# Sorting edges beside the first products: two ranking steps in a product round, and the list stage folded in

## The edit

The one-hot tables and the histogram move behind the start of the products; the twelve weight blocks are split in three parts of four, the last two during the second round. The ranking steps start in round 10 and run two to a round of a product tile, so that they end after round 51; `tile_histogram`, `look_up`, `ranks` and `one_hots` themselves are unchanged. From round 53 on the list of sorted edges is read, turned, spread and compared in pieces beside the remaining products, and `list_edges` is gone. The splits of W2, W3 and W4 move to GpSimd in the message stage: W2 in its first tiles, the two others in its last.

```diff
+def in_rounds(eng, rounds, loop, unroll, one_round):
+
+
+    first, last = loop
+    assert first % unroll == 0 and (last - first) % unroll == 0
+    for i in range(first):
+        one_round(i, i % unroll)
+    with eng.Fori(0, (last - first) // unroll, 1) as turn:
+        step = turn * unroll + first
+        for u in range(unroll):
+            one_round(step + u, u)
+    for i in range(last, rounds):
+        one_round(i, i % unroll)
...
-    def use(self, st):
-
-        self.w_in = st.sb(self.name + "_in", [P, self.blocks, D])
+    def use(self, st, w_in=None):
+
+        self.w_in = w_in or st.sb(self.name + "_in", [P, self.blocks, D])
...
-    def fill(dve):
-        for k in range(w.shape[1]):
+    def fill(dve, blocks=range(w.shape[1])):
+        for k in blocks:
...
-        HU = 13
-        assert NT <= P and SR * SC == E and (SC - 2) % HU == 0
+        assert NT <= P and SR * SC == E and SC % 8 == 0
+        PAIRS, LAG, LIST = SC // 2, 10, 53
+        LOOP = (24, 48)
...
-                load_weights(sp, weights, [(w[:, 0:2 * KC, :], W1[0:2 * D, :]), (w[:, 2 * KC:, :], W3[0:D, :])])
-                sp.dma_start(bias[0][:, :], row_of_all(b1)).then_inc(weights, 16)
-                sp.dma_start(bias[2][:, :], row_of_all(b3)).then_inc(weights, 16)
+                load_weights(sp, weights[0], [(w[:, 0:KC, :], W1[0:D, :])])
+                sp.wait_ge(zeroed, 2)
+                sp.dma_start(xt[0][:, :], rows(x, 0)).then_inc(x_in[0], 16)
+                load_weights(sp, weights[1], [(w[:, KC:2 * KC, :], W1[D:2 * D, :])])
+                sp.dma_start(xt[1][:, :], rows(x, 1)).then_inc(x_in[1], 16)
+                load_weights(sp, weights[2], [(w[:, 2 * KC:, :], W3[0:D, :])])
+                sp.dma_start(bias[0][:, :], row_of_all(b1)).then_inc(bias_in, 16)
+                sp.dma_start(bias[2][:, :], row_of_all(b3)).then_inc(bias_in, 16)
                 sp.dma_start(rec[:, :, 2:], attr.rearrange("(p t) d -> p t d", t=SC)).then_inc(attr_in, 16)
                 sp.wait_ge(packed, 2)
                 sp.dma_start(sorted_edges[E:NSORT, :], padding[:, :]).then_inc(padded, 16)
-                sp.wait_ge(zeroed, 2)
...
-                over_tiles(sp, NT, 4, (0, load), (2, store))
+                def list_on_sync():
+
+                    sp.wait_ge(padded, 16)
+                    for s in range(4):
+                        sp.wait_ge(scattered[s], 16 * SC // 4)
+                    sp.dma_start(lst[:, :, :], sorted_edges[:, 0:2].rearrange("(t p) c -> p t c", p=P),
+                                 allow_slow_non_contiguous=True).then_inc(read, 16)
+                    yield from pause(3)
+                    sp.wait_ge(key_rows_made, 1)
+                    sp.dma_start(edge_keys, key_rows[:, :]).then_inc(keys_stored, 16)
+                    yield
+                    sp.wait_ge(keys_stored, 16)
+                    for n, t in enumerate(range(0, NET, CHUNK)):
+                        size = min(CHUNK, NET - t)
+                        wait(sp, same_made, n - 1)
+                        sp.dma_start(key_part[n % 2][:, 0:size, :],
+                                     bass.AP(tensor=edge_keys.tensor, offset=edge_keys.offset + t * P,
+                                             ap=[[0, P], [P, size], [1, P]])).then_inc(spread[n % 2], 16)
+                        if n > 0:
+                            yield from pause(2)
+
+                listing = list_on_sync()
+
+                def one_round(i, s):
+                    if not isinstance(i, int) or 2 <= i < NT:
+                        load(i, s)
+                    if not isinstance(i, int) or 2 <= i < NT + 2:
+                        store(i - 2, (s - 2) % 4)
+                    if isinstance(i, int) and i >= LIST:
+                        next(listing, None)
+
+                in_rounds(sp, NT + 2, LOOP, 4, one_round)
...
-                dve.wait_ge(weights, 64)
-                fill_w(dve)
...
+                def prepare():
+
+                    nc.vector.tensor_tensor(hi_all[:, :, :], hi_f[:, :].unsqueeze(2).to_broadcast([SR, SC, NT]),
+                                            c["count"][0:SR, 0:NT].unsqueeze(1).to_broadcast([SR, SC, NT]),
+                                            ALU.is_equal).then_inc(hot, 1)
+                    yield
+                    for t in range(0, SC, SC // 2):
+                        nc.vector.tensor_tensor(lo_all[:, t:t + SC // 2, :],
+                                                lo_f[:, t:t + SC // 2].unsqueeze(2).to_broadcast([SR, SC // 2, P]),
+                                                c["count"][0:SR, :].unsqueeze(1).to_broadcast([SR, SC // 2, P]),
+                                                ALU.is_equal).then_inc(hot, 1)
+                        yield
...
+                    yield
+                    dve.wait_ge(hist, 1)
+                    nc.vector.tensor_copy(deg[:, :], p_tile[:, 0:NT]).then_inc(prefix, 1)
...
+                    yield from pause(2)
+                    dve.wait_ge(end_sum, 1)
+                    nc.vector.tensor_copy(ends[:, :], p_look[:, 0:NT]).then_inc(based, 1)
...
+                    yield from pause(2)
+                    dve.wait_ge(first_t, 1)
+                    nc.vector.tensor_copy(count[0][:, :], p_tile[0:NT, P:2 * P]).then_inc(counted, 1)
...
-                over_tiles(dve, SC, 4, (1, first_tiles(NT, rest)), (2, first_tiles(NT, lambda t, s: evacuate(0, t, s))),
-                           (1, ranks), (0, one_hots), (2, first_tiles(NT, lambda t, s: evacuate(2, t, s))))
...
+                    yield from pause(2)
+                    dve.wait_ge(read, 16)
+                    nc.vector.tensor_copy(c["keys"][:, 0:NET], lst[:, :, 1]).then_inc(keyed, 1)
...
+                    yield from pause(3)
+                    for n, t in enumerate(range(0, NET, CHUNK)):
+                        size = min(CHUNK, NET - t)
+                        dve.wait_ge(spread[n % 2], 16 * (n // 2 + 1))
+                        nc.vector.tensor_copy(firsts[:, t:t + size], key_part[n % 2][:, 0:size, 0]).then_inc(join, 1)
+                        nc.vector.tensor_tensor(c["same"][:, t:t + size, :], key_part[n % 2][:, 0:size, :],
+                                                c["keys"][:, t:t + size].unsqueeze(2).to_broadcast([P, size, P]),
+                                                ALU.is_equal).then_inc(same_made, 1)
+                        yield from pause(2)
...
+                preparing, listing = prepare(), list_on_dve()
+                dve.wait_ge(weights[0], 16)
+                fill_w(dve, range(0, KC))
+
+                def one_round(i, s):
+                    some = not isinstance(i, int)
+                    if some or 1 <= i <= NT:
+                        rest(i - 1, (s - 1) % 4)
+                    if not some and i == 1:
+                        for n in range(1, NPROD):
+                            dve.wait_ge(weights[n], 16)
+                            fill_w(dve, range(n * KC, (n + 1) * KC))
+                        dve.wait_ge(bias_in, 32)
+                    if some or 2 <= i <= NT + 1:
+                        evacuate(0, i - 2, (s - 2) % 4)
+                    for u in range(2):
+                        if some or 0 <= i - LAG - 1 < PAIRS:
+                            q, qs = i - LAG - 1, (s - LAG - 1) % 4
+                            ranks(2 * q + u, u)
+                        if some or 0 <= i - LAG < PAIRS:
+                            q = i - LAG
+                            one_hots(2 * q + u, u)
+                    if some or 2 <= i <= NT + 1:
+                        evacuate(2, i - 2, (s - 2) % 4)
+                    if not some and i >= 2:
+                        next(preparing, None)
+                    if not some and i >= LIST:
+                        next(listing, None)
+
+                in_rounds(dve, NT + 2, LOOP, 4, one_round)
...
+                def prepare():
+
+                    pe.wait_ge(hot, 3)
+                    for t in range(SC):
+                        ins = nc.tensor.matmul(p_tile[:, 0:NT], lo_all[:, t, :], hi_all[:, t, :],
+                                               start=t == 0, stop=t == SC - 1)
+                        if t == SC // 2:
+                            yield
+                    ins.then_inc(hist, 1)
+                    yield from pause(2)
+                    pe.wait_ge(prefix, 3)
...
-                over_tiles(pe, SC, 4, (1, tile_histogram), (1, first_tiles(NT, turn)),
-                           (2, first_tiles(NT, lambda t, s: multiply(0, t, s))), (1, look_up),
-                           (2, first_tiles(NT, lambda t, s: multiply(1, t, s))),
-                           (2, first_tiles(NT, lambda t, s: multiply(2, t, s))))
...
+                def one_round(i, s):
+                    some = not isinstance(i, int)
+                    sorting = some or 0 <= i - LAG - 1 < PAIRS
+                    q = i - LAG - 1
+                    if sorting:
```

(179 more changed lines are left out.)

94 lines of the change are left out of this document (6 added, 88 removed).

## The computation

```python
src, dst = (edge_index[0], edge_index[1])
edge_feat = jnp.concatenate([x[src], x[dst], edge_attr], axis=-1)
h = mish(edge_feat @ W1 + b1)
messages = mish(h @ W2 + b2)
agg = jax.ops.segment_sum(messages, dst, num_segments=x.shape[0])
u = mish(jnp.concatenate([x, agg], axis=-1) @ W3 + b3)
out = u @ W4 + b4
```

## Where the time went without the edit

| | before |
|---|---|
| time, median of 3 | 3833.98 us (3826.69 to 3836.43) |
| the profiled execution: time, span | 3832.15 us, 3830.5 us |
| TensorE busy in the span | 3324.5 us (87%) |
| VectorE busy | 2630.1 us (69%) |
| GpSimd busy | 2002.1 us (52%) |
| ScalarE busy | 1406.4 us (37%) |
| mean granted TensorE clock | 0.934 |
| moved by DMA | 717.77 MB, mean 187 GB/s |

### Profiler output for the unedited kernel

The page is one execution under the profiler, slowest core; times in us unless marked ns, Lnnn a source line. Parts: engine busy times, 40 slices in busy tenths (PEclk is TensorE's granted clock), DMA queues, the critical chain, the costliest instruction groups (busy, mean ns, idle before and its releaser), DMA issues. The chain is left out here.

```text
span 3830.5 us, 61755 instructions
## 1 busy us (share of the span) xinstructions
PE 3324.5 (87%) x15228; PEld 2487.9 (65%) x15228; DVE 2630.1 (69%) x5868; ACT 1406.4 (37%) x3144; POOL 2002.1 (52%) x2301
## 2 busy tenths in 40 slices
PE   6999999939999799999777999588796669975999
PEld 4888888826666577777523887577684137741777
DVE  5333333339999599999823998799343768853899
ACT  0111111108999566666533111355212112221222
POOL 1111111156666399999754776334574657754332
PEclk9999999969999899999888999677798989998999
DMA  3333333355555344444297666577452979978898
GB/s 115 119 116 116 116 116 116 116 159 151 162 161 163 119 139 144 143 142 142 90 286 255 210 217 195 188 256 251 124 169 82 315 268 305 309 278 308 273 295 266
DMA packets 400003, 717.77 MB, mean 187 GB/s; under 512 B 101226, under 2 KB 103833, under 8 KB 399770
## 3 DMA queue, kind: packets, MB, share of 16 engines
q1 hardware_dynamic: 333610, 524.76, 41.4%
q0 software_dynamic: 66288, 191.78, 16.5%
HBM read 421.49 MB, written 294.76 MB: 187 GB/s over the span
## 5 line engine op out<-in xcount | busy, mean ns | idle before, releaser
L445 DVE TENSOR_TENSOR sort_res<-sort_p_out,sort_bias 128x512 f32<-128x512 f32 x158 | 109.3, 692 | 390.2 <-PE sort_p_out L242 390.2
L242 PE MATMUL sort_p_out<-sort_w_lo,sort_xT_hi 128*128 128x512 f32 x948 | 371.1, 391 | 0.0
L242 PE MATMUL sort_p_out<-sort_w_hi,sort_xT_hi 128*128 128x512 f32 x948 | 370.6, 391 | 0.0
L548 POOL CAST sort_pos_i<-sort_rank 125x1 int32 (+1 forms) x80 | 17.0, 212 | 570.4 <-DVE sort_rank L434 513.6
L242 PE MATMUL sort_p_out<-sort_w_hi,sort_xT_lo 128*128 128x512 f32 x948 | 271.7, 408 | 0.0
L242 PEld LDWEIGHTS sort_p_out<-sort_w_lo,sort_xT_hi 128*128 128x128 f32 x948 | 178.2, 188 | 40.3
L242 PEld LDWEIGHTS sort_p_out<-sort_w_hi,sort_xT_hi 128*128 128x128 f32 x948 | 178.1, 188 | 39.8
L1903 POOL TENSOR_TENSOR heads_xt<-heads_xt,heads_shift_row 128x512 f32<-128x512 f32 x79 | 106.3, 1348 | 185.8 <-DMA heads_xt<-x 158.4
L520 ACT COPY sort_res<-sort_p_out 128x512 f32<-128x512 f32 x79 | 46.4, 587 | 415.1 <-PE sort_p_out L242 415.1
L242 PEld LDWEIGHTS sort_p_out<-sort_w_hi,sort_xT_lo 128*128 128x128 f32 x948 | 166.6, 189 | 26.4
L927 DVE COPY sums_res<-sums_p_sum 128x512 f32<-128x512 f32 x158 | 107.7, 690 | 90.4 <-DMA sums<-sums_res 61.7
(11 more groups left out here) (469 smaller groups left out, 10672.9 us busy)
## 6 DMA issues: line engine op xcount, KB each, us to landing
sums<-sums_res SPq DMA_DIRECT2D x237, 256.0 KB, 4.4
from_src<-sort_res SPq DMA_DIRECT2D x79, 256.0 KB, 2.0
from_dst<-sort_res SPq DMA_DIRECT2D x79, 256.0 KB, 2.6
from_x<-sort_res SPq DMA_DIRECT2D x79, 256.0 KB, 2.0
sums<-messages_res SPq DMA_DIRECT2D x79, 256.0 KB, 2.0
update_fx<-from_x SPq DMA_DIRECT2D x79, 256.0 KB, 2.6
x<-update_res SPq DMA_DIRECT2D x79, 256.0 KB, 3.8
conv_xt<-x SPq DMA_DIRECT2D x79, 256.0 KB, 3.0
```

Source lines behind the costliest of these rows:

```text
L242: ins = nc.tensor.matmul(out, x_half[:, i, :], w_half[:, j, :], start=n == 0, stop=n == len(products) - 1)
L445: nc.vector.tensor_tensor(res[n][s % 2][:, :], p_out[n][:, :], bias[n][:, :], ALU.add)\
```

## Expected

The prediction took TensorE to bound the first stage and summed -40 + 6 + 8 + 2 - 43.5 + 6 + 3 + 52 = -6.5 us, about 3828 us. The range was 3798 to 3850 us.

## Measured

The edit cost 0.71% of the run time.

| | before | after |
|---|---|---|
| time, median | 3831.78 us (3826.69 to 3836.43, 4 runs) | 3859.61 us (3858.07 to 3860.88, 4 runs) |
| span of the profiled execution | 3830.5 us | 3859.2 us |
| mean granted TensorE clock | 0.934 | 0.934 |

The ratio after to before is 1.0071, with a 95% interval of 1.0057 to 1.0084: slower by about 27 us. The time lies above the forecast range.

A forecast was written before the change was run, and what follows sets the result against it.

The forecast's parts named there:

- 40 us off: Start of the first stage: products no longer wait for tables, histogram and all twelve splits, an estimated 40 us earlier.
- TensorE's wait for the low table: First stage, VectorE's round 4: TensorE waits for the second half of the low table and an eviction, 6 us.
- The step that failed: Start of the first stage: with four blocks loaded and split near 14 us, the first tile ends near 26 us.
- priced it at 1.3 us a boundary: Boundaries between ranked rounds: TensorE stands some 1.3 us at each of 39 for the rank, 52 us.
- 43.5 us off: End of the first stage: the list stage's 47.5 us goes, but some 4 us to drain and change stages remain.
- 3 forecast: List beside the products: its slow read stands in the queue ahead of an x tile, 3 us given back.
- 10 were forecast with the turned keys: First stage: the histogram's 80 matmuls in TensorE's stream, 8 us, and prefix sums and transposed keys, 2 us.
- the second step that failed: Head of the message stage: loading two more megabytes ahead of its first rows, 6 us given back.
- -40 + 6 + 8 + 2 + 3 + 52: First-stage terms: earlier start -40, low table 6, histogram 8, prefix sums and keys 2, list read 3, boundary stalls 52.

## Afterwards

### Why the forecast was wrong: one stall came as forecast, another was not seen

Measured: 3859.6 against 3831.8 us, slower by 27 us (ratio 1.0071, 1.0057 to 1.0084). Forecast: 6.5 us faster, 3828 us. The main cause of the outcome is that TensorE, which bounds the first stage, was given two new kinds of gap that together cost more than the folding saves. One is a wait for VectorE at each of the 39 boundaries between rounds with ranking steps, the other a wait of 22.8 us for the third tile of x. With products put between a look-up and the next histogram the kernel fell by 55 us; with the edge attributes loaded in eight later parts it fell by 28 us, level with the kernel before. With both, and the message stage's weights loaded later, it took 0.9863 of the time of the kernel before, 52 us less. So moving the work beside the products is worth about 52 us, and the order in which it was done took that and 27 us more.

- *The start.* The forecast took 40 us off, since the products no longer wait for tables and histogram. The first product did start 42 us earlier (15.19 against 57.23 us), and TensorE's wait for the low table was 6.2 us, as forecast (6). **The step that failed** is the one that let the products run on from the first tile: the sum has no term for the third x tile, which came 22.8 us late and cost 25.4. Before, the load of the edge attributes and what stood behind it in the queue ran under the tables and the histogram and cost nothing. The trace of before shows it in rows that the forecast did not use, above all a store of 29 KB whose issue takes 36.66 us (start, duration, SyncE's queue, line, transfer):

```profile
6.78 0.98 SPq L338 DMA_DIRECT2D sort_rec<-in_edge_attr_dram  x1
7.82 36.66 SPq L340 DMA_DIRECT2D sorted_edges<-sort_padding  x1
44.52 0.89 SPq L348 DMA_DIRECT2D sort_xt<-in_x_dram  x2
```

  The store's semaphore was long there (its memsets end at 3.75 us). Once the products start early, the third tile needs to land before 26 us, and it lands at 49: 22.8 us of idle TensorE. In the stretches of 27 to 50 and 50 to 60 us the granted clock (1.2 GHz is 0.5, 2.4 GHz is 1.0) was 0.61 and 0.88. The columns are the stretch and its length in us, the busy us of PE, PEld, DVE, ACT and POOL, the granted clock, the DMA share and GB/s:

```profile
27.00:50.00 23.00, 0.55 (x3) 0.56 (x4) 7.02 (x2) 0.00 (x0) 0.00 (x0) 0.61 0.39 111
50.00:60.00 10.00, 10.00 (x44) 8.30 (x43) 1.70 (x3) 1.17 (x2) 0.00 (x0) 0.88 0.28 105
```

  The round behind the gap took 10.04 us, against 8.62 for the same round with the attributes in eight parts. By the traces those eight parts ended the last product 25.4 us earlier: 22.8 of the gap, 1.4 of this round and 1.2 in other rounds. The 28 us of the times are the same within their uncertainty of 7.
- *What holds the tile.* The load of the attributes moves 2.5 MB. In the changed kernel the DMA engines move about 400 GB/s until 18 us and then 80 to 89 GB/s until 46 us, while this load runs; it takes 32.4% of the engines' time there, in packets of some 4 KB. With only the padding store moved, the long issue went over to the x tile (34.22 us) and the time stayed. Issued first and on a queue of its own, the load slowed the weights and the first tiles instead (TensorE's first wait became 27.4 us) and nothing was gained. The Trainium skill, "DMA: Bandwidth & Descriptors", section "Issuing engines are not separate DMA queues", says that DMAs from any engine end up on the same 16 DMA engines; that run agrees, with 225 to 240 GB/s for all loads together where the weights and tiles had gone at about 400 without this load beside them. In eight parts, each behind its round's tile, the load moved about 90 GB/s as before, and TensorE's gap was gone. So what is shown is that this load, slow as it is, makes the gap by standing ahead of the tile, and that the store doesn't. Why it runs at 86 GB/s with two thirds of the engines' time unused stays open.
- *The ranking steps.* The forecast saw that a round ends with a look-up and the next begins with a histogram that needs its rank, and priced it at 1.3 us a boundary, 52 us. Measured: 39 waits of 44.7 us in all, and ranked rounds of 11.2 us; with half a product between they took 9.93 us, the last product ended 51.4 us earlier, and the kernel took 55 us less. From the look-up's start to the rank's end were 1.38 us, where the forecast had about 1.4. This step was right in mechanism and size, and it is the largest single debt.
- *The list.* 43.5 us off was forecast; the way from the last product to the messages fell from 47.5 to 4.2 us, 43.3. Its reads beside the products made two rounds 4.2 us longer, 2.4 of them a wait for an x tile (3 forecast). Histogram and prefix sums cost about 4 and 0.4 us of TensorE, where 10 were forecast with the turned keys.
- *The message stage* is the second step that failed, a term that was mis-sized: forecast 6 us, measured 18.5 (462.05 us from its first transfer to its join, against 443.53). At its head 2 MB of weights stand ahead of the zeros, whose landing the first attribute rows wait for: the first result is stored 9.4 us later in the stage. With the weights loaded later the stage took 4.8 us less, which is the part of the 9.4 that a run shows. The other 9.1 us are at its tail, where GpSimd now splits two weights; the forecast has no term for that. It is VectorE that pays. The timeline of the changed kernel, one such split:

```profile
1269.12 0.69 DVE L805 SCALAR_TENSOR_TENSOR messages_h<-messages_first_w,messages_first_z 128x512 f32<-128x512 f32 x1
...
1269.92 3.43 POOL L237 TENSOR_TENSOR w_lo<-messages_w_in,w_hi 128x512 fp32r<-128x512 f32 x2
...
1270.42 1.78 DVE L781 SCALAR_TENSOR_TENSOR messages_first_w<-messages_first_w 128x512 f32<-128x512 f32 x1
...
1272.13 1.77 DVE L781 SCALAR_TENSOR_TENSOR messages_second_w<-messages_second_w 128x512 f32<-128x512 f32 x1
```

  While GpSimd subtracts two weight blocks (1.72 us each), two VectorE operations with both inputs in SBUF take 1.78 and 1.77 us instead of 0.69. The Trainium skill, "SBUF — State Buffer", section "Who interferes with whom", says that a VectorE instruction with two SBUF inputs contends with a GpSimd instruction that reads SBUF; these rows agree, with 1.1 us more for each. The last stretch of the stage, before and after (columns as above; VectorE's busy time is the third of the engines'), has the same 64 VectorE instructions in both:

```profile
1236.00:1284.00 48.00, 40.46 (x159) 25.83 (x157) 38.45 (x64) 39.31 (x71) 9.74 (x16) 0.97 0.28 96
1253.00:1310.00 57.00, 44.48 (x160) 27.61 (x158) 45.61 (x64) 39.73 (x72) 27.57 (x32) 0.90 0.24 82
```

  VectorE is busy for 7.2 us more in them, most of the 9.1 us. Of these, 6.7 us are in three groups of operations with both inputs in SBUF (means of 0.70 to 0.71 us before, 0.90 to 1.06 after); those with an input in PSUM stay at 0.68 to 0.69 us. That the splits cause all of the 9.1 us was not tried alone.

The sum of the changed kernel by its trace: last product 51.2 us later, list stage 43.3 us shorter, message stage 18.5 us longer, the rest of the span 2.3 us longer: 28.7 us, the difference of the spans. The forecast's terms for the same places were 31 us (-40 + 6 + 8 + 2 + 3 + 52), 43.5 off, 6 and nothing: it was 20 us short in the first stage, 12.5 us in the message stage and 2.3 us behind it. Of the 20 us, 25.4 are the third tile's gap and what followed, 1.2 a wait for the second weights' halves and 1.2 the list's reads; against them stand 5.6 us that histogram, prefix sums and keys cost less and 2 us more at the start. The 2.3 us behind the message stage are less than two executions of one kernel differ by (3826.7 to 3836.4 us before).

### What to carry to other kernels

Before work is moved to start earlier, list the transfers that ran under the idle time that goes: a short DMA whose issue takes tens of microseconds is a sign that a transfer in front of it is slow, and the first thing that now needs a tile pays for it. In this case the sign stood in the trace of before. When two steps of a chain between two engines are put in one round, write down the order on the in-order engine across the round's edge as well: each hand-over needs independent work behind it, also between the last step of a round and the first of the next. GpSimd's free time isn't free while VectorE is full: ask what its operations do to the ones beside them.

### What the runs showed of the hardware that was not expected

- A load of 2.5 MB, in rows of 256 bytes on the SBUF side, ran at 86 GB/s in packets of some 4 KB and with 32.4% of the DMA engines' time in use, where other transfers just before it ran at about 400 GB/s. The issue of the transfer behind it took up to 36.66 us.
- Cut in eight parts, the same load went in packets under 512 bytes and at about the same rate.
- The same load issued first, by another engine, slowed the others: TensorE could turn its first tile at 27.4 us instead of 10.7.
- Around 22.8 us of standing, TensorE's granted clock was 0.61 from 27 to 50 us and 0.88 in the ten microseconds behind it.
- VectorE operations with two SBUF inputs went from 0.69 to 1.78 us beside two GpSimd subtractions of 1.7 us each.
